# Four layers on one chip: filler matmuls in TensorE's gaps, and new static orders for all engines

## The edit

A bf16 tile of zeros, `idle`, is set at the start, and four new operations multiply it with itself into a PSUM bank that is free at that point (and is overwritten afterwards): 9 matmuls ahead of everything, 8, 4 and 3 before the token products of LSTM cells 9, 11 and 15, 4 at each of three masks of the transformer part and 4 in the MLP part, 40 in all.

All four order strings are new: nearly the same operations in another order (the new words are `first_fill`, `fill_products`, `t_fill`, `m_fill` and VectorE's `idle`). In the strings VectorE's two-operand work and GpSimd's wide work are placed so as to stand apart in time. Cut to the fillers and the recurrence's part of the orders:

```diff
+def fill(nc, t, bank, count):
+    for _ in range(count):
+        nc.tensor.matmul(bank, t["idle"][:, 0, :], t["idle"][:, :, :], start=True, stop=True)
...
+    def first_fill(_):
+        pe.wait_ge(s["idle_ready"], 1)
+        fill(nc, t, b_G[0][:, :, :], 9)
...
+    def idle(_):
+        vec.memset(t["idle"][:, :, :], 0.0).then_inc(s["idle_ready"], 1)
...
+LSTM_FILL = {9: 8, 11: 4, 15: 3}
+MASK_FILL = {4: 4, 5: 4, 8: 4}
+UP_FILL = 4
...
+    def fill_products(c):
+        k, b = cell(c)
+        after(pe, s["gate_ready"][b], gates_before(k))
+        fill(nc, t, t["psum"][LSTM_BANKS[b][0]][:, :, :], LSTM_FILL[c])
...
+    def fill_mask(n):
+        g, h = divmod(n, HEADS)
+        pe.wait_ge(s["probs_ready"], (g - 1) * HEADS + h + 1)
+        fill(nc, t, t["psum"][h][:, :, :], MASK_FILL[n])
...
+    def fill_up(i):
+        b = i % 2
+        pe.wait_ge(tr["probs_ready"], (NG - 1) * HEADS + B_UP[b][1] + 1)
+        after(pe, s["gelu_ready"], i * 2 - 2)
+        fill(nc, t, t["psum"][B_UP[b][0]][:, :, :], UP_FILL)
...
 TENSOR = """
-    squaring:23 squaring:24 token_products:3 squaring:25 token_products:8 rayleigh_product:0 token_products:10
-    state_products:10 rayleigh_sums:0 token_products:5 token_products:12 state_products:12 token_products:7
-    state_products:7 token_products:14 token_products:9 token_products:16 state_products:16 token_products:11
-    token_products:18 state_products:11 state_products:18 token_products:13 state_products:13 token_products:20
-    state_products:20 token_products:15 t_turn_h:0 token_products:17 state_products:17 t_turn_h:1 token_products:19
...
+    state_products:6 token_products:1 squaring:23 squaring:24 token_products:3 squaring:25 token_products:8
+    rayleigh_product:0 token_products:10 rayleigh_sums:0 state_products:10 token_products:5 token_products:12
+    state_products:12 token_products:7 state_products:7 fill_products:9 token_products:14 token_products:9
+    token_products:16 state_products:16 fill_products:11 token_products:11 token_products:18 state_products:11
+    state_products:18 token_products:13 state_products:13 token_products:20 state_products:20 fill_products:15
+    token_products:15 token_products:17 t_turn_h:0 t_turn_h:1 state_products:17 token_products:19 t_spread:0
...
 GPSIMD = """
-    constants:0 causal:0 root:0 rstd:0 rstd:1 split_rows:0 rstd:2 rstd:3 rstd:4 rstd:5 rstd:6 rstd:7 split_high:6
-    fresh_kept:6 split_high:10 split_high:12 fresh_kept:10 split_high:7 fresh_kept:12 split_high:16 fresh_kept:7
-    split_high:11 split_high:13 split_high:18 split_high:20 fresh_kept:16 fresh_kept:11 fresh_kept:18 fresh_kept:13
...
+    constants:0 root:0 causal:0 rstd:0 rstd:1 rstd:2 split_rows:0 rstd:3 rstd:4 rstd:5 rstd:6 rstd:7 split_high:6
+    fresh_kept:6 split_high:10 split_high:12 split_high:7 fresh_kept:10 fresh_kept:12 split_high:16 fresh_kept:7
+    split_high:11 split_high:13 split_high:18 split_high:20 fresh_kept:16 fresh_kept:11 fresh_kept:18 fresh_kept:13
```

More of the change, by code:

```diff
@@ L79 @@
 TENSOR = """
[L80 to L89, removed]
@@ L95 @@
[L95 to L104, removed]
@@ L105 @@
-    m_up:7 m_down:6 m_down:7
+    first_fill:0 fuse:0 keys:0 fuse:1 sum_squares:0 values:0 squaring:0 keys:1 squaring:1 scores:0 keys:2
+    sum_diagonal:2 values:1 squaring:2 scores:1 scores:2 squaring:3 fuse_layer_1:0 squaring:4 turn_probs:0 keys:3
+    mix:0 scores:3 sum_diagonal:5 turn_probs:1 values:2 squaring:5 mix:1 turn_probs:2 squaring:6 squaring:7 mix:2
+    values:3 turn_x:4 turn_probs:3 sum_diagonal:8 scores:4 squaring:8 values:4 squaring:9 turn_x:5 mix:3 squaring:10
+    scores:5 turn_probs:4 sum_diagonal:11 turn_x:6 values:5 mix:4 squaring:11 scores:6 turn_probs:5 squaring:12
@@ new lines @@
+    values:6 squaring:13 turn_x:7 mix:5 sum_diagonal:14 scores:7 squaring:14 turn_probs:6 spread_1:0 squaring:15
+    mix:6 squaring:16 values:7 sum_diagonal:17 turn_probs:7 squaring:17 project_1:0 mix:7 spread_1:1 spread_2:0
+    squaring:18 project_1:1 project_2:0 spread_2:1 spread_1:2 squaring:19 project_2:1 token_products:0
+    sum_diagonal:20 project_1:2 squaring:20 token_products:2 squaring:21 spread_1:3 squaring:22 spread_2:2
+    project_1:3 token_products:4 spread_2:3 project_2:2 token_products:6 sum_diagonal:23 project_2:3
@@ new lines @@
+    token_products:15 token_products:17 t_turn_h:0 t_turn_h:1 state_products:17 token_products:19 t_spread:0
+    t_project:0 state_products:19 token_products:21 state_products:21 t_turn_x1:0 t_mask:0 t_mask:1 t_mask:2
+    t_mask:3 t_keys:0 t_queries:0 t_turn_h:2 t_scores:0 t_spread:1 t_project:1 t_values:0 t_fill:4 t_fill:5
+    t_turn_h:3 t_turn_x1:1 t_mask:4 t_mask:5 t_mask:6 t_mask:7 t_queries:1 t_spread:2 t_keys:1 t_project:2
+    t_turn_probs:0 t_turn_probs:1 t_values:1 t_scores:1 t_turn_probs:2 t_turn_probs:3 t_turn_inv:0 t_mix:0
@@ new lines @@
+    t_turn_x1:2 t_fill:8 t_mask:8 t_out:0 t_spread:3 t_queries:2 t_keys:2 t_values:2 t_project:3 t_mask:9 t_mask:10
+    t_mask:11 t_turn_probs:4 t_turn_probs:5 t_turn_probs:6 t_turn_probs:7 t_scores:2 t_turn_inv:1 t_mix:1
+    t_turn_x1:3 t_mask:12 t_out:1 t_mask:13 t_queries:3 t_values:3 t_keys:3 t_mask:14 m_turn:0 t_mask:15
+    t_turn_probs:8 t_turn_probs:9 t_turn_probs:10 t_turn_probs:11 t_scores:3 t_turn_inv:2 t_mix:2 t_out:2
+    t_turn_probs:12 t_turn_probs:13 m_fill:0 m_turn:1 m_up:0 t_turn_probs:14 t_turn_probs:15 t_turn_inv:3 t_mix:3
@@ L106 @@
+    m_turn:2 m_up:1 t_out:3 m_down:0 m_down:1 m_turn:3 m_up:2 m_turn:4 m_up:3 m_down:2 m_down:3 m_turn:5 m_up:4
+    m_up:5 m_turn:6 m_down:4 m_down:5 m_turn:7 m_up:6 m_up:7 m_down:6 m_down:7
 """
 SCALAR = """
-    copy_keys:0 copy_values:0 copy_keys:1 exps:0 copy_values:1 copy_keys:2 exps:1 copy_probT:0 copy_probT:1 exps:2
-    copy_keys:3 copy_values:2 copy_probT:2 normalise_a:0 copy_xT:4 copy_values:3 exps:3 slopes:4 normalise_a:1
-    copy_values:4 copy_probT:3 copy_xT:5 high_W:0 exps:4 slopes:5 copy_probT:4 normalise_a:2 exps:5 copy_xT:6
@@ L111 @@
[L111 to L125, removed]
+    copy_keys:0 copy_values:0 copy_keys:1 copy_keys:2 exps:0 exps:1 copy_probT:0 copy_keys:3 copy_values:1 exps:2
@@ new lines @@
+    copy_probT:1 copy_values:2 copy_probT:2 normalise_a:0 exps:3 copy_xT:4 copy_values:3 normalise_a:1 copy_probT:3
+    high_W:0 slopes:4 copy_values:4 copy_xT:5 exps:4 normalise_a:2 copy_probT:4 slopes:5 copy_values:5 copy_xT:6
+    exps:5 normalise_a:3 slopes:6 copy_probT:5 copy_xT:7 copy_values:6 exps:6 normalise_a:4 slopes:7 copy_probT:6
+    copy_m1:0 exps:7 high_W:1 copy_values:7 copy_probT:7 normalise_a:5 high_W:2 high_W:3 copy_m1:1 normalise_a:6
+    relu_2:0 copy_m1:2 relu_2:1 gates:0 tanh_cell:0 normalise_a:7 gates:2 tanh_cell:2 copy_m1:3 gates:4 tanh_cell:4
@@ new lines @@
+    relu_2:2 relu_2:3 gates:6 gates:1 tanh_cell:1 tanh_cell:6 gates:3 gates:8 tanh_cell:8 tanh_cell:3 gates:10
+    tanh_cell:10 gates:5 tanh_cell:5 gates:12 tanh_cell:12 gates:7 tanh_cell:7 gates:14 tanh_cell:14 gates:9
+    tanh_cell:9 gates:16 tanh_cell:16 gates:11 gates:18 tanh_cell:11 tanh_cell:18 gates:13 tanh_cell:13 gates:20
+    gates:15 tanh_cell:20 tanh_cell:15 gates:17 t_copy_m1:0 tanh_cell:17 gates:19 tanh_cell:19 gates:21 t_copy_x1T:0
+    tanh_cell:21 t_copy_k:0 t_copy_q:0 t_copy_m1:1 t_exps:0 t_exps:1 t_exps:2 t_exps:3 t_copy_x1T:1 t_copy_q:1
@@ new lines @@
+    t_copy_m1:2 t_copy_k:1 t_copy_v:0 t_copy_pT:0 t_copy_pT:1 t_copy_v:1 t_copy_pT:2 t_copy_pT:3 t_exps:4
+    t_copy_inv:0 t_exps:5 t_copy_x1T:2 t_exps:6 t_exps:7 t_copy_q:2 t_copy_m1:3 t_copy_k:2 t_norm2:0 t_copy_v:2
+    t_copy_pT:4 t_copy_pT:5 t_copy_pT:6 t_copy_pT:7 t_copy_inv:1 t_exps:8 t_exps:9 t_copy_x1T:3 t_exps:10 t_copy_q:3
+    t_exps:11 t_copy_k:3 m_copy:0 t_copy_v:3 t_copy_pT:8 t_copy_pT:9 t_copy_pT:10 t_copy_pT:11 t_norm2:1
+    t_copy_inv:2 t_exps:12 t_exps:13 t_exps:14 t_exps:15 t_copy_pT:12 t_copy_pT:13 t_copy_pT:14 t_copy_pT:15
@@ L126 @@
+    m_copy:1 t_copy_inv:3 t_norm2:2 m_gelu:0 m_gelu:1 m_gelu:2 m_gelu:3 m_copy:2 m_copy:3 m_gelu:4 m_gelu:5 m_gelu:6
+    m_copy:4 m_gelu:7 t_norm2:3 m_copy:5 m_gelu:8 m_gelu:9 m_gelu:10 m_gelu:11 m_copy:6 m_copy:7 m_gelu:12 m_gelu:13
     m_gelu:14 m_gelu:15 m_norm1a:0 m_norm1a:1 m_norm1a:2 m_norm1a:3 m_norm1a:4 m_norm1a:5 m_norm1a:6 m_norm1a:7
@@ L128 @@
 VECTOR = """
[L129 to L143, removed]
@@ L144 @@
-    split_low:1 split_first:3 kept_part:6 split_low:3 invert_trace:23 fresh_part:1 keep_square:23 hidden:1 hidden:6
-    split_first:8 keep_square:24 split_low:8 keep_square:25 split_low:10 fresh_part:3 fresh_part:8 rayleigh:0
-    hidden:8 hidden:3 split_first:5 split_low:5 split_low:12 kept_part:10 hidden:10 fresh_part:5 split_low:7
-    laplacian:0 kept_part:12 hidden:5 hidden:12 split_first:14 split_low:14 kept_part:7 hidden:7 split_first:9
-    split_low:9 fresh_part:14 split_low:16 split_low:11 fresh_part:9 hidden:14 split_low:13 split_low:18
@@ L149 @@
-    kept_part:16 split_low:20 hidden:9 hidden:16 kept_part:11 hidden:11 kept_part:18 hidden:18 scale_Wq:0
```

(85 more changed lines are left out.)

## The computation

```python
# x: [128 items, 128 nodes, 128 channels]
def L0(x):   # causal attention with adj as bias
    q, k, v = split(x @ Wqkv)
    return (softmax(where(causal, q @ k.T / sqrt(C) + adj, NEG)) @ v) @ Wo
def L1(h):   # graph attention
    Wh = h @ W
    e = leaky(Wh @ a1 + (Wh @ a2).T)
    return softmax(where(adj == 0, -inf, e)) @ Wh
def L2(x):   # two graph convolutions, then LSTMs over windows of p nodes
    h = relu(adj @ (x @ Wg0 + bg0)); h = relu(adj @ (h @ Wg1 + bg1))
    for p in 1, 2, 3, 4:
        h[:, p-1::p] = lstm_last(windows(h, p))      # recurrent over p steps
    return h
def L3(x):   # Laplacian scaled by its largest eigenvalue, 4-head attention, MLP
    L_norm = 2 * L / eigvalsh(L)[-1] - eye
    x1 = relu(layernorm((L_norm @ x) @ Wc + bc)) + x
    x2 = layernorm(x1 + attention(x1, 4 heads, mask=adj > 0) @ Wo + bo)
    return layernorm(x2 + gelu(x2 @ W1 + b1) @ W2 + b2)
for layer in L0, L1, L2, L3:
    x = layernorm(x + layer(x))
```

## Where the time went without the edit

| what | value |
|---|---|
| time, median of 3 runs | 251.52 us (250.86 to 253.61) |
| the profiled execution: its time, its span | 249.72 us, 247.6 us |
| spans of the 8 cores | 245.0 to 247.6 us |
| busy: TensorE (PE), VectorE (DVE), ScalarE (ACT), GpSimd (POOL) | 208.2, 185.0, 162.7, 68.4 us |
| last matmul | before 235 us |

### One profiled run, no edit

The page is one execution under the profiler, slowest core; times in us unless marked ns, Lnnn a source line. Parts: engine busy times, 40 slices in busy tenths (PEclk is TensorE's granted clock), DMA queues, the critical chain, the costliest instruction groups (busy, mean ns, idle before and its releaser), DMA issues.

```text
span 247.6 us, 4775 instructions; the slowest of 8 cores (245.0 to 247.6 us)
## 1 busy us (share of the span) xinstructions
PE 208.2 (84%) x1446; PEld 167.8 (68%) x1446; DVE 185.0 (75%) x658; ACT 162.7 (66%) x448; POOL 68.4 (28%) x93
## 2 busy tenths in 40 slices
...
GB/s 152 170 293 305 31 0 3 2 0 4 0 3 0 1 1 3 0 0 0 0 0 3 1 0 3 0 0 0 5 0 3 0 4 0 3 1 3 0 86 85
DMA packets 6860, 7.21 MB, mean 29 GB/s; under 512 B 1202, under 2 KB 5811, under 8 KB 6580
## 3 DMA queue, kind: packets, MB, share of 16 engines
...
## 4 chain that ended last, share of the span: by engine, by line
PE 53%; DVE 23%; ACT 11%; issue 7%; POOL 2%; DMA 2%; POOLq 0%; DVEq 0%; ACTq 0%
PE bank L1030 7%; PE bank L997 5%; PE bank L999 4%; PE bank L998 4%; ACT raw L1256 4%; PE bank L1210 3%; PE bank L528 3%; DVE mlp_st L294 2%; DMA adjs<-in_adjs_dram 2%; PE bank L644 2%; PE bank L652 2%; PE bank L688 2%; PE bank L863 1%; ACT gate L1047 1%; PE bank L853 1%
## 5 line engine op out<-in xcount | busy, mean ns | idle before, releaser
L1047 ACT ACTIVATE gate<-bank,cols 128x512 f32<-128x512 f32 (+2 forms) x78 | 41.0, 563 | 19.5 <-PE bank L1030 13.5
L997 PE MATMUL bank<-token_high,W_high 128*128 128x512 f32 (+2 forms) x78 | 29.5, 378 | 5.6 <-DVE token_high L1096 3.1
L1030 PE MATMUL bank<-state,raw 128*128 128x256 f32 (+2 forms) x96 | 28.6, 443 | 0.0
L998 PE MATMUL bank<-token_high,W_low 128*128 128x512 f32 (+2 forms) x78 | 26.7, 342 | 0.0
L999 PE MATMUL bank<-token_low,W_high 128*128 128x512 f32 (+2 forms) x78 | 26.7, 342 | 0.0
L1256 ACT ACTIVATE raw<-bank,tr_top 128x128 f32<-128x128 f32 x64 | 22.7, 411 | 1.1 <-DVE tr_top L1353 1.1
L1030 PEld LDWEIGHTS bank<-state,raw 128*128 128x128 f32 x96 | 17.8, 193 | 6.6 <-issue 2.9
L1426 POOL TENSOR_TENSOR tr_rstd<-tr_var,half 128x4 f32<-128x4 f32 x12 | 12.5, 1042 | 35.2 <-DVE tr_var L309 35.2
L997 PEld LDWEIGHTS bank<-token_high,W_high 128*128 128x128 f32 x78 | 15.7, 201 | 9.5 <-issue 5.0
L986 POOL TENSOR_TENSOR gate<-gate 128x256 f32<-128x256 f32 (+2 forms) x12 | 10.8, 896 | 38.2 <-ACT gate L1047 38.2
L1053 ACT ACTIVATE gate<-cell 128x512 f32<-128x512 f32 (+2 forms) x22 | 11.1, 511 | 12.6 <-DVE cell L1079 9.6
...
## 6 DMA issues: line engine op xcount, KB each, us to landing
...
bg<-bpart SPq DMA_DIRECT2D x9, 0.5 KB, 1.7
```

Source lines behind the costliest of these rows:

```text
L997: nc.tensor.matmul(bank(t, k, b, g), t["W_high"][:, q, g, :], high, start=True, stop=False)
L998: nc.tensor.matmul(bank(t, k, b, g), t["W_low"][:, q, g, :], high, start=False, stop=False)
L1030: nc.tensor.matmul(bank(t, k, b, g), t["raw"][:, 1, q * GATES + g, :], view(L["state"], k, b), start=False, stop=True) \
L1047: nc.scalar.activation(view(L["gate"][g], k, b), bank(t, k, b, g), ACT.Tanh if g == G else ACT.Sigmoid, bias=t["cols"][:, q * GATES + g:q ...
```

## On the chip

Run time went up by 1.0%.

The changed kernel took 254.18 us (median of 4 runs, 253.77 to 254.57), the kernel before 251.32 us beside it. The ratio is 1.0102, 95% interval 1.0062 to 1.0142. The profiled execution took 254.16 us, its slowest core spans 252.0 us.

What follows compares the result with a forecast made beforehand. TensorE was taken to bound the kernel to about 110 us, then chains through other engines. From 251.5 us, minus 1.8 (clock), plus 0.5 (filler delay), minus 2.4 (VectorE apart from GpSimd) gave 247.8 us, range 244.0 to 252.5.

Steps and rivals of the forecast that it cites:

- The step that failed: Up to about 110 us TensorE bounds the kernel, busy 19.45 us of 20 from 20 to 40 us; filler wins nothing there.
- the strongest way to the other side: Static orders make engines wait for unready work and fillers hold TensorE: 253.5 us; slower by over 1% had 0.14.
- its second half: Fillers hold TensorE as scores or state products come due; with waits from static orders, 253.5 us.
- VectorE's two-operand work apart from GpSimd's: In the recurrence, new orders avoid slow 128x336 operations (0.84 against 0.51 us): perhaps eight pairs at 0.3 us, 2.4 us saved.
- 1.8 us won: From 110 us on, fillers in TensorE's gaps hold core 1's clock: at most 2.6 us between two cores, 1.8 counted.
- 0.5 us paid: Fillers of about 0.23 us each delay true work where a gap is too short: 0.5 us charged in all.
- a comparison of two cores: Core 3, clock 1.00 in both stretches, ends after 245.0 us, core 1 after 247.6: at most 2.6 us to keep.
- The last 13 us: The kernel's end, with no TensorE work, hardly changes; no term in the sum.

## Looking back

### Why the prediction was wrong

The forecast was 247.8 us with a range of 244.0 to 252.5; 254.18 us were measured.

**The main cause: the new orders lengthen the two attention layers, the first 60 us, where TensorE had no time to spare.** At the same clock these layers take 49.6 to 49.9 us in the new orders and 46.2 to 46.4 in the old ones with the same fillers. With the new orders kept and all fillers removed the kernel was 2.1% slower than before, and with the old orders and all fillers it was level (1.0024), so the orders are the cause and not the fillers. With new orders up to 131 us and old ones behind it took 253.4 us, the other way round 251.3 us.

**What it consists of.** TensorE's waits between 12 and 61 us rose from 1.1 to 3.6 to 3.8 us on all eight cores. They are mostly those of the squarings, which go from TensorE to VectorE and back. One of 0.90 us comes from two squarings that now stand side by side on TensorE. The others, 1.56 and 1.09 us, stand behind VectorE operations that GpSimd's 1x768 subtractions hold up: a pair of them took 2.48 us, where such a pair takes 0.59 unhindered. With these subtractions shortened the changed kernel took 252.0 us (1.0013), and the waits fell to 1.8 us; the same edit gave the kernel before 0.5%. So of the 1.0% lost, what the fillers win already taken off, about 0.4% is the collision, which the new order leaves uncovered; the times alone don't set this share apart from noise, the waits in the traces show it. The other 0.6% stays when the subtractions are shortened in both kernels, and is the order of the work. Which of its words cost this was not tried, and it isn't all in the waits: on the slowest core the way from the first product of `x` to the first scores product also became longer, 7.0 us instead of 4.7.

**The step that failed** is the first. I wrote that TensorE bounds the kernel up to 110 us and that filler can win nothing there, and put no term for this stretch into the sum. That is right for the fillers in the gaps (the nine at the start did save some cores 1.4 us, but not the slowest), but the orders of this stretch were new too. An engine that is busy 19.45 of 20 us has nothing to win and up to all of its slack to lose: a serial chain (product, copy, next product) that was hidden behind other products surfaces as soon as one link slips. That static orders make engines wait was the story that I named as the strongest way to the other side, with 253.5 us; I gave it too little weight, and its second half, fillers that hold TensorE up, was not the cause.

**A second term failed: VectorE's two-operand work apart from GpSimd's, 2.4 us forecast, none found.** The collisions moved, they didn't go. In the recurrence on core 5 the additions of 128x336 fell from 591 to 508 ns (four of them) and the products of 128x336 from 978 to 494 ns (two), but the products of 128x512 rose from 685 to 772 ns (six) and those of 128x256 from 413 to 621 ns (two). With all other products and additions of the cell and the low parts of the tokens they sum to 36.3 us before and 36.3 us after, and the products that write the hidden state, not counted in this, to 12.9 and 12.7 us. I had priced one slow operation and multiplied it by eight, without looking for what the new order would bring together, and the costliest collision was outside the recurrence. The additions of 128x336 in the kernel after (core 1; busy us, mean ns), of which one took 0.84 us before:

```profile
L1102 DVE TENSOR_TENSOR cell<-gate 128x336 f32<-128x336 f32 x4 | 2.0, 509 | 0.1
```

**The fillers: 1.8 us won and 0.5 us paid, forecast.** The mechanism holds in the changed kernel: there the granted clock of the slowest core is 1.00 in each stretch of 20 us from 20 us to the end of TensorE's work, and the slowest core's recurrence takes 65.0 us against 67.2 us with the fillers taken out. Their worth in the new orders was larger than forecast: the ratio is 1.0102 with them and 1.0208 without, about 2.7 us of 251.5 (from two sets of runs). With the old orders they were worth nothing, so the term was right only for the orders that it was not worked out from. It came from a comparison of two cores of the kernel before that left something out. Cores 3, 5 and 6 kept the full clock in the gap at cell 9 and needed 63.4 to 63.5 us for the rest of the recurrence, core 1 65.2; but then their clock fell later, and they needed 49.3 to 49.4 us to the last transformer scores, core 1 48.1. So about 1.2 of the 1.8 us were lost again. Core 3 before, with a mean clock of 0.83 (busy times in the order TensorE, its weight loads, VectorE, ScalarE, GpSimd; then clock, DMA share, GB/s):

```profile
160.00:170.00 10.00, 7.05 (x60) 5.08 (x60) 9.41 (x35) 5.53 (x20) 2.69 (x4) 0.83 0.00 0
```

The fillers behind the first nine are also 31, not 27 as the forecast counts. The nine at the start made no difference that could be measured: with them left out the ratio was 1.0090 instead of 1.0102.

**The last 13 us hardly change:** this held, 14.6 us from the last down projection to the end before, 14.5 us after (slowest core).
